# Attention scores: the causal mask moves from TensorE products into a VectorE add

**Profile.** One profiled execution on the slowest core, in us unless ns is written; L12 is line 12 of the kernel. 1 busy time (PEld: TensorE's weight loads), 2 busy tenths in 40 slices (PEclk: granted clock), 3 DMA queues, 4 the chain that ended last, 5 costly groups with the idle time before them and its releaser, 6 DMA issues. The chain is left out here.

```text
span 6467.5 us, 78599 instructions
## 1 busy us (share of the span) xinstructions
PE 6093.2 (94%) x25316; PEld 3907.4 (60%) x25316; DVE 4231.1 (65%) x5558; ACT 3554.5 (55%) x6449; POOL 5034.0 (78%) x3828
## 2 busy tenths in 40 slices
PE   7999999999999999999998699995999999999999
PEld 3444444444444444444443488884888888888887
DVE  6999999999999999999999467777000000000000
ACT  5667677767676776767676478872222222222221
POOL 6999999999999999999999687751454554554554
PEclk9999999999999999999999999997999999999999
DMA  3545554545555455545455234443566666666554
GB/s 123 166 166 166 168 167 164 168 166 165 170 165 169 164 171 166 167 166 170 165 163 165 90 104 124 122 137 47 178 190 183 181 189 183 183 188 182 175 170 123
DMA packets 564794, 1029.82 MB, mean 159 GB/s; under 512 B 90722, under 2 KB 259172, under 8 KB 529824
## 3 DMA queue, kind: packets, MB, share of 16 engines
q1 hardware_dynamic: 457280, 669.05, 32.3%
q0 software_dynamic: 107104, 355.74, 18.6%
HBM read 926.31 MB, written 88.60 MB: 157 GB/s over the span
## 5 line engine op out<-in xcount | busy, mean ns | idle before, releaser
L365 POOL TENSOR_TENSOR m_dbu<-m_du,m_bb 128x1024 f32<-128x1024 f32 x1024 | 2393.4, 2370 | 0.0
L743 PE MATMUL m_y_bank<-m_prod,m_ident 128*128 128x512 f32 x4096 | 1977.4, 612 | 143.3 <-POOL m_prod L374 143.3
L516 ACT ACTIVATE m_decay<-m_delta,m_a_neg 128x512 f32<-128x512 f32 x2048 | 1419.6, 695 | 724.8 <-DVE m_h L626 722.8
L743 PEld LDWEIGHTS m_y_bank<-m_prod,m_ident 128*128 128x128 f32 x4096 | 789.1, 196 | 1123.0 <-issue 907.1
L1750 DVE TENSOR_SCALAR e_ye<-e_ybank,e_share 128x256 f32<-128x256 f32 x270 | 118.2, 479 | 1769.0 <-PE e_ybank L1783 1769.0
L626 DVE TENSOR_TENSOR_SCAN m_h<-m_decay,m_h_end,m_dbu 128x512 f32<-128x512 f32 x1024 | 1258.4, 1265 | 3.4 <-ACT m_decay L516 2.5
L626 DVE TENSOR_TENSOR_SCAN m_h<-m_decay,m_dbu 128x512 f32<-128x512 f32 x1024 | 1196.2, 1204 | 13.8 <-ACT m_decay L516 13.2
L1731 ACT ACTIVATE e_a<-e_ubank 128x512 f32<-128x512 f32 x540 | 322.4, 597 | 1474.5 <-PE e_ubank L1774 1461.0
L374 POOL TENSOR_TENSOR m_prod<-m_h,m_cb 128x1024 f32<-128x1024 f32 x416 | 985.2, 2368 | 19.8 <-issue 15.0
L1774 PE MATMUL e_ubank<-e_xT,s_w 128*128 128x256 f32 x4320 | 979.2, 380 | 1.3 <-ACT e_xT L1722 1.3
L1783 PE MATMUL e_ybank<-s_w,e_a 128*128 128x256 f32 x4320 | 954.5, 379 | 0.7 <-ACT e_a L1731 0.7
(11 more groups left out here) (210 smaller groups left out, 6487.4 us busy)
## 6 DMA issues: line engine op xcount, KB each, us to landing
m_bb<-rows_bc SPq DMA_DIRECT2D x1024, 256.0 KB, 3.7
m_cv<-rows_bc SPq DMA_DIRECT2D x608, 256.0 KB, 3.9
m_cb<-rows_bc SPq DMA_DIRECT2D x416, 256.0 KB, 3.4
m_xin<-in_x SPq DMA_DIRECT2D x32, 512.0 KB, 5.6
m_xres<-in_x SPq DMA_DIRECT2D x32, 512.0 KB, 5.4
x<-m_xres SPq DMA_DIRECT2D x32, 512.0 KB, 5.9
a_xa<-x SPq DMA_DIRECT2D x64, 256.0 KB, 2.8
a_xr<-x SPq DMA_DIRECT2D x64, 256.0 KB, 3.1
```

The lines of the kernel that those rows point to most:

```text
L365: nc.gpsimd.tensor_tensor(dbu[:, slot], du[:, q[1], p * PC:(p + 1) * PC], bb[:, slot].unsqueeze(1).to_broadcast([P, PC, T]), ALU.mult).the ...
L516: nc.scalar.activation(decay[:, cc], delta[:, r, c], ACT.Exp, scale=a_neg[:, c, n:n + 1]).then_inc(decay_done, 1)
L743: ins = nc.tensor.matmul(y_bank[:, cc], ident[:], prod[:, slot, cc], start=False, stop=(n == NS - 1))
```

**Old kernel.**

| what | value |
|---|---|
| time, median of 3 runs | 6470.39 us (6470.28 to 6472.1) |
| profiled execution: time, span | 6469.26 us, 6467.5 us |
| busy over the span: PE, DVE, ACT, POOL | 94%, 65%, 55%, 78% |
| scores' products, first and last start | 3698.3 us, 4315.4 us |
| mask products: count, first and last start | 256, 3696.4 us, 4314.1 us |

**Computes.**

```python
S, B, H = hidden_states.shape          # 16, 1024, 256; 16 heads of 16, 8 of them for keys and values
scores = jnp.einsum('sbhd,tbhd->bhst', q, k) / jnp.sqrt(jnp.float32(HEAD_DIM))
causal = jnp.tril(jnp.ones((S, S), bool))
attn = jax.nn.softmax(jnp.where(causal[None, None], scores, NEG), axis=-1)   # NEG = -1e9
attn_out = jnp.einsum('bhst,tbhd->sbhd', attn, v).reshape(S, B, H)
```

**Modification.** The four mask products of each item go away, and with them the two bf16 tiles that they read; the products of queries and keys now start their accumulation themselves. VectorE builds an f32 mask of 128x16 once, at the start of the stage. For each item it adds that mask, broadcast over 32 segments, as it copies the scores from PSUM to SBUF, then takes the maximum from SBUF, then subtracts it in SBUF: three passes over 128x512 in place of two. TensorE waits for the add of the item two before, in place of that item's subtraction.

```diff
@@ GpSimd, start of the stage
-            nc.gpsimd.memset(rows_of[:], 0.0).then_inc(s_const, 1)
-            nc.gpsimd.memset(causal[:], 0.0).then_inc(s_const, 1)
+            nc.gpsimd.iota(row_i[:], pattern=[[0, 1]], base=0, channel_multiplier=1).then_inc(s_const, 1)
+            nc.gpsimd.iota(place_i[:], pattern=[[1, S]], base=0, channel_multiplier=0).then_inc(s_const, 1)
...
-            nc.gpsimd.affine_select(out=rows_of[:], ...)
-            nc.gpsimd.affine_select(out=causal[:], ...).then_inc(s_const, 1)
@@ VectorE, start of the stage
+            nc.vector.tensor_scalar(row_i[:], row_i[:], S - 1, None, ALU.bitwise_and).then_inc(mask_done, 1)
+            dve.wait_ge(mask_done, 1)
+            nc.vector.tensor_copy(row_f[:], row_i[:]).then_inc(mask_done, 1)
+            nc.vector.tensor_copy(place_f[:], place_i[:]).then_inc(mask_done, 1)
+            dve.wait_ge(mask_done, 3)
+            nc.vector.tensor_scalar(mask[:], place_f[:], row_f[:], -1.0e9, ALU.is_gt, ALU.mult).then_inc(mask_done, 1)
+            dve.wait_ge(mask_done, 4)
@@ VectorE, centre(k)
                 wait(dve, score_made, k + 1)
                 wait(dve, probs_made, k - 1)
-                nc.vector.reduce_max(mx[:, k % 2], scores, axis=AXX).then_inc(centred, 1)
-                dve.wait_ge(centred, 2 * k + 1)
-                nc.vector.tensor_tensor(sm[:, k % 2], scores, mx[:, k % 2].unsqueeze(2).to_broadcast([P, SEGS, S]),
+                nc.vector.tensor_tensor(sm[:, k % 2], scores, mask[:].unsqueeze(1).to_broadcast([P, SEGS, S]),
+                                        ALU.add).then_inc(centred, 1)
+                dve.wait_ge(centred, 3 * k + 1)
+                nc.vector.reduce_max(mx[:, k % 2], sm[:, k % 2], axis=AXX).then_inc(centred, 1)
+                dve.wait_ge(centred, 3 * k + 2)
+                nc.vector.tensor_tensor(sm[:, k % 2], sm[:, k % 2], mx[:, k % 2].unsqueeze(2).to_broadcast([P, SEGS, S]),
                                         ALU.subtract).then_inc(centred, 1)
@@ TensorE, scores(k)
-                wait(pe, centred, 2 * (k - 1))
-                for r in range(4):
-                    nc.tensor.matmul(score[32 * r:32 * r + 32, k % 2], rows_of[:].rearrange("p a s -> p (a s)"),
-                                     causal[:].rearrange("p g t -> p (g t)"), start=True, stop=False)
+                if k >= 2:
+                    pe.wait_ge(centred, 3 * (k - 2) + 1)
                 wait(pe, q_taken, block_done(k))
                 wait(pe, k_placed[k % 2], turns(k, 2, KV))
...
-                                           kx[:, k % 2, :, l], start=False, stop=(l >= GL - 4))
+                                           kx[:, k % 2, :, l], start=True, stop=True)
```

More of the change, by code:

```diff
@@ L810, in attention_stage @@
         ident = sb("ident", [P, P])
-        rows_of = sb("rows_of", [S, PAIR, S], BF16)
-        causal = sb("causal", [S, SEGS, S], BF16)
+        row_i = sb("row_i", [P, 1], I32)
+        row_f = sb("row_f", [P, 1])
+        place_i = sb("place_i", [P, S], I32)
+        place_f = sb("place_f", [P, S])
+        mask = sb("mask", [P, S])
         minus_half = sb("minus_half", [P, SP2])
@@ L876, in attention_stage @@
         centred = sem("centred")
+        mask_done = sem("mask_done")
         exp_done = sem("exp_done")
@@ L953, in _ @@
                 sp.dma_start(dst, src).then_inc(s_w, 16)
-            sp.wait_ge(s_const, 8)
+            sp.wait_ge(s_const, 7)
             for step in range(STEPS):
@@ L989, in _ @@
                                     base=0, pattern=[[-1, P]], channel_multiplier=1).then_inc(s_const, 1)
[L990 to L993, removed]
             nc.gpsimd.memset(kx[:], 0.0).then_inc(s_const, 1)
@@ L1033, in place_values @@
                     nc.gpsimd.dma_start(vbd[rows, k % 2, g], vtr[rows, k % TURN_RING, g % 2]).then_inc(v_placed[k % 2], 16)
-            pool.wait_ge(s_const, 8)
+            pool.wait_ge(s_const, 7)
             for step in range(STEPS):
@@ L1047, in _ @@
             act.wait_ge(s_w, 16 * 4)
-            act.wait_ge(s_const, 8)
+            act.wait_ge(s_const, 7)
             def normalise(k):
@@ L1083, in exponent @@
             def exponent(k):
-                wait(act, centred, 2 * k + 2)
+                wait(act, centred, 3 * k + 3)
                 nc.scalar.activation(sm[:, k % 2], sm[:, k % 2], ACT.Exp).then_inc(exp_done, 1)
@@ L1150, in _ @@
         def _(dve):
-            dve.wait_ge(s_const, 8)
+            dve.wait_ge(s_const, 7)
+            nc.vector.tensor_scalar(row_i[:], row_i[:], S - 1, None, ALU.bitwise_and).then_inc(mask_done, 1)
[5 more added lines that the diff above has]
+            dve.wait_ge(mask_done, 4)
             def statistics(k):
@@ L1246, in _ @@
             pe.wait_ge(s_w, 16 * 4)
-            pe.wait_ge(s_const, 8)
+            pe.wait_ge(s_const, 7)
             TAKEN_BY = {"router": (router_taken, 1), "norm": (norm_taken, 1), "proj": (proj_taken, 2),
```

**Predicted.** The prediction took TensorE to bound the middle of the attention stage: 55 items x 0.28 us saved 15.4 us, less about 2 us lost in the last nine, giving 13.4 us and 6457 us, between 6448 and 6466.

**Effect.** About level: a run takes 0.2% less time than it did.

The changed kernel takes 6459.71 us (median of 20 runs), the kernel before 6472.09 us in the same session (20 runs): 12.4 us less, a ratio of 0.998 with a 95% interval of 0.9974 to 0.9986. The profiled execution of the changed kernel has a span of 6457.2 us, 10.3 us under that of the kernel before. The median gain is 0.19% and the interval reaches from 0.14% to 0.26%, so it is not decided whether the gain is over or under 0.2%.

The account below looks back on a forecast made before the run.

Parts of the forecast that it names:

- That TensorE sets the pace in the middle, and VectorE's pass is free there: Middle of attention stage: TensorE busy 20.00 of 20 us; VectorE's added 0.69 us pass fits its 2.0 us wait per item.
- The four products run side by side, so 0.32 us an item leaves TensorE, of which a little stays: Middle of the stage: removing the mask products frees 0.32 us an item on TensorE; 0.28 us taken as gained.
- About 55 of 64 items gain: Attention stage: about 55 of 64 items run like the middle, 0.28 us saved each, 15.4 us in all.
- The last nine items lose about 2 us: End of the stage: mask removal gives nothing, the added pass stretches each step 0.25 us, about 2 us lost.
- The start of the stage counts as nothing: Start of the stage: GpSimd loses some constants, VectorE gains a few small instructions; counted as nothing.
- The sum: Whole kernel: 15.4 us saved less 2 us lost is 13.4 us, giving 6457 us.
- The way to the other side: All 64 items: VectorE's chain, not TensorE, ends each step, 0.69 us longer, kernel about 6514 us; slower had chance 0.05.

**Why the prediction was right or wrong.**

The main cause of the outcome: TensorE fills the steps of the middle of the attention stage, and four mask products left each of them. With the products a middle step takes 10.85 us (433.84 us for 40), without them 10.52 us (420.68 us). Whether VectorE adds the mask makes no difference there: with the mask left out on both engines 40 steps took 420.51 us, with the mask on both engines 433.88 us. With the mask products issued twice the middle step took 11.06 us.

- **That TensorE sets the pace in the middle, and VectorE's pass is free there:** right, by these four numbers; the add took 0.69 us, as priced by the subtraction, and came mostly out of VectorE's wait for the projection (from 2.0 to 1.2 us a step).
- **The four products run side by side, so 0.32 us an item leaves TensorE, of which a little stays:** the first half was right. The second was not: nothing stayed. The forecast took 0.28 us and the steps show 0.33 us, because the waits ahead of the score products are covered by the products still running in front of them: the score products start 0.53 us after these, as the mask products did.
- **About 55 of 64 items gain:** too many. 43 steps, from item 13 to item 56, gain 14.1 us. The step that failed is the one that took the first dozen items for steps like those of the middle. TensorE was full in most of them too (79.40 of 80 us before the change). But in the eight steps from item 4 to item 12 the projection has not begun, a step has 7.6 us of TensorE work, and GpSimd, with 7.9 us of small operations and DMA issues and no wait for another engine, is level with it. GpSimd could not let the gain through, so that TensorE's saved time became waiting (73.46 of 80 us busy), and the change made GpSimd's step longer: 8.3 us, since the subtraction now reads two tensors from SBUF and GpSimd's 0.20 us operations that fall into it take up to 0.74 us. The other four of the dozen gained 0.3 us each, and the twelve together lost 2.5 us where 3.4 us (12 x 0.28) had been counted as won. With the add written back into PSUM, and so one SBUF tensor fewer to read, GpSimd's step was 7.86 us and the loss was gone (92.38 against 92.32 us before), but the gain that had been counted for these twelve steps did not come either. The forecast looked at TensorE and VectorE only, and not at GpSimd.
- **The last nine items lose about 2 us:** about 1 us was lost in the end part as a whole, but elsewhere than forecast. The steps of the last items gained 1.0 us, and from the last scores to the routing stage 2.1 us were lost; the runs that have the add show 101.0 to 102.4 us there, those that have not 97.7 to 98.9 us. What causes these 2 us is not shown. The 1.0 us may be chance: the kernel before ran one of its last eight steps at a granted clock of 0.51 to 0.64, near the lower level of 1.2 GHz, and that step took 8.40 us where the seven others took 6.9 to 7.8 us; the changed kernel kept 1.00. These eight steps vary by up to 2.8 us from kernel to kernel, so this part is read from single profiles and stays rough.
- **The start of the stage counts as nothing:** 0.3 us more in the profile.
- **The sum,** 15.4 - 2 = 13.4 us, stands beside 12.4 us measured. Between the two profiles it is 10.3 us: an item of the middle is worth more than was taken (0.33 for 0.28 us, 2.1 us in 43 steps), the first dozen, a fifth of the items counted (12 of 55), brought 5.8 us less than was counted, the end lost 1.0 us less and the start 0.3 us more. The errors cancel in part, and that the medians come within 1 us of the forecast is luck in part.
- **The way to the other side,** VectorE's chain ending each step, at 44 us: with the add beside the products the kernel took 6477.52 us, 4.7 us more than before, and the middle step did not move.

**What to carry to other kernels.**

Work that moves from a full engine to one that waits is worth its start-to-start time on the full engine, times the steps that this engine fills. Count those steps from the pipeline: while it fills and drains, another engine may set the pace or stand right behind the full one, and there the same change gives nothing or costs. That an engine is busy all the time does not tell this (79.40 of 80 us here); how near the next engine's step is to it does (7.9 beside 7.6 us). A pass that moves its operands from PSUM to SBUF can slow an engine that has no part in the change, so look at who else works in that moment, GpSimd above all.

**What the runs showed of the hardware that had not been expected.**

While the score products run, some operations of other engines take up to 2.5 times as long as elsewhere and end about when the products end. In the changed kernel near the end of the stage:

```profile
4263.11 1.41 DVE L1211 TENSOR_TENSOR a_hid<-a_side,a_u 128x512 f32<-128x512 f32 x1
...
4263.23 1.42 ACT L1085 ACTIVATE a_sm<-a_sm 128x512 f32<-128x512 f32 x1 [2.20 <-DVE a_sm L1180]
...
4263.40 1.23 PE L1280 MATMUL a_score<-a_kx,a_qT 128*32 128x128 f32 x32 [1.11 <-DMA a_kx<-a_kT]
```

The two operations mostly take 0.69 and 0.62 us; here both take 0.7 to 0.8 us more and end at 4264.52 and 4264.65, about when the score products end (4264.63, a modelled end). The kernel before shows a like picture in a middle step, on three engines at once:

```profile
3906.48 1.45 DVE L1221 TENSOR_SCALAR a_n<-a_hid,a_moments,a_rs 128x256 f32<-128x256 f32 x2
3906.53 1.46 ACT L1096 COPY a_oT<-a_side 128x512 f32<-128x512 f32 x1
...
3906.79 1.25 PE L1272 MATMUL a_score<-a_kx,a_qT 128*32 128x128 f32 x32
3906.85 1.12 POOL L1011 TENSOR_TENSOR a_rs<-a_tmp,a_minus_half 128x2 f32<-128x2 f32 x1
```

They end at 3907.93, 3907.99 and 3907.97, and the next products start at 3907.97. The VectorE and GpSimd operations of these rows may also have held each other up. It is not so for every operation: ScalarE's copy L1081 of the values, 0.62 us, is lengthened by over 0.15 us in 16 of the 52 cases of the changed kernel in which it falls beside the score products and would end before them. The Trainium skill, page "SBUF — State Buffer", section "SBUF: two separate sides", says that on the engines' side only the port pair of VectorE and GpSimd is contended and that TensorE and ScalarE wait for nobody; these rows show ScalarE's exponential, which reads and writes SBUF alone, at 1.42 us in place of 0.62 beside TensorE's products, and the measurement decides. The score products load weights whose 32 columns lie 512 bytes apart in SBUF; that this is the reason was not tried.

After some stops TensorE's granted clock fell to 0.50, its lower level of 1.2 GHz: after 2.53 us without a product with the add left out (0.50 from 3771 to 3773 us), after 2.39 us with the add back in PSUM (4272 to 4278 us), after 1.70 us with the products twice (4282 to 4286 us). After a stop of 2.01 us at 4306.73 us in the changed kernel it stayed at 1.00. Such stops, and the slower stretches behind them, are part of why the first and last steps of the stage vary from kernel to kernel.
